# Moving two rounding rests on VectorE in a fused linear-attention and channel-mix kernel

## What was changed

VectorE subtracts xr's rounded half (`rest_xr`) directly after the query feature map, ahead of `normalise(i - 1, 1)`, where it ran behind it and behind the statistics of the next macro-tile. GpSimd waits for this rest before its parity product. ScalarE rounds x (`round_x`) after one chunk copy of the values instead of two, and ahead of the first copy of the sums; the second chunk's copy comes after both. VectorE subtracts the rounded x (`rest_x`) ahead of the second norm (`normal2`), and in the prologue ahead of the residual and the statistics too. The last macro-tile keeps the copy of the sums behind one chunk copy, with three after it. The arithmetic is the same.

```diff
@@ gpsimd
                 run_state(TILES * i - 1)
+                pool.wait_ge(xr_lo_ready, i - 1)
                 parity_q(i)
@@ scalar, prologue
             copy_sums(2)
-            values_for_pairs(1, (0, 1))
+            values_for_pairs(1, (0,))
             round_x(2)
-            values_for_pairs(1, (2,))
+            values_for_pairs(1, (1, 2))
             copy_sums(3)
@@ scalar, loop
                 half_sigmoid(i - 2)
-                values_for_pairs(i, (0, 1))
-                copy_sums(TILES * i)
+                values_for_pairs(i, (0,))
                 if i + 1 < MACROS:
                     round_x(i + 1)
-                values_for_pairs(i, (2, 3) if i == LAST else (2,))
+                    copy_sums(TILES * i)
+                    values_for_pairs(i, (1, 2))
+                else:
+                    copy_sums(TILES * i)
+                    values_for_pairs(i, (1, 2, 3))
                 keep_x2T(i - 1)
@@ vector, prologue
             keep_f(FV)
+            rest_x(2)
             residual1(0)
             statistics2(0)
-            rest_x(2)
             normal2(0)
@@ vector, loop
                 feature_map(i, q_exp, q_relu, phi_q, q_raw_ready, (q_par_ready,), phi_q_ready)
+                rest_xr(i - 2)
                 normalise(i - 1, 1)
                 if i + 1 < MACROS:
                     statistics1(i + 1)
-                rest_xr(i - 2)
                 feature_map(i, k_exp, k_relu, phi_k, k_raw_ready, (pe_ktok,), phi_k_ready)
@@
                 mask_scores(i, 0)
-                normal2(i - 1)
                 if i + 1 < MACROS:
                     rest_x(i + 1)
+                normal2(i - 1)
                 mask_scores(i, 1)
```

## What the kernel has to compute

```python
def block(x):
    h = layernorm(x)                                   # eps 1e-5
    q, k, v = h @ W_q.T, h @ W_k.T, h @ W_v.T          # split into 16 heads of 16
    pq, pk = elu(q) + 1, elu(k) + 1
    # causal: y_i = sum_{j<=i} (pq_i . pk_j) v_j / max(sum_{j<=i} pq_i . pk_j, 1e-6)
    x = x + y @ W_o.T
    h = layernorm(x)
    prev = shift_one_token(h)                          # zeros ahead of the first token
    xr = mu_r * h + (1 - mu_r) * prev
    xk = mu_k * h + (1 - mu_k) * prev
    return x + sigmoid(xr @ F_r.T) * (relu(xk @ F_k.T) ** 2 @ F_v.T)
```

## Where the time went without the edit

| | |
|---|---|
| median of 3 runs | 172.4 us (172.35 to 172.46) |
| profiled execution, its time | 171.98 us |
| its span, slowest core | 170.3 us (cores 169.5 to 170.3) |
| busy: TensorE / VectorE / ScalarE / GpSimd | 92% / 81% / 70% / 37% |
| chain that ended last | PE 72%, DVE 16%, issue 5%, ACT 5%, POOL 1% |
| granted TensorE clock | 0.997 to 1.0 of full |

### One profiled run, no edit

How to read it: one execution, slowest core, us unless ns; L and a number is a source line. 1 busy time by engine, 2 the same in 40 slices (tenths; PEclk the granted TensorE clock), 3 DMA queues, 4 the chain that set the end, 5 groups by cost and what they waited for, 6 DMA issues and landing times.

```text
span 170.3 us, 7412 instructions; the slowest of 8 cores (169.5 to 170.3 us)
## 1 busy us (share of the span) xinstructions
PE 157.0 (92%) x3140; PEld 141.1 (83%) x3140; DVE 137.2 (81%) x367; ACT 118.9 (70%) x300; POOL 62.9 (37%) x76
## 2 busy tenths in 40 slices
PE   5999889978999998999899998999899999989892
PEld 5998778767898897989798997989798999878691
DVE  6589969697999769898689769798789766899853
ACT  8655946857597776977697876968687778943350
POOL 5598364432513263134514262134605250320200
PEclk9999999999999999999999999999999999999999
DMA  4882000020000000210013000300010000101011
GB/s 126 237 247 71 4 4 4 6 65 0 4 0 4 8 2 2 92 39 4 0 34 99 4 0 4 123 6 4 0 62 9 4 0 4 65 4 64 0 64 63
DMA packets 6849, 6.51 MB, mean 38 GB/s; under 512 B 928, under 2 KB 6816, under 8 KB 6816
## 3 DMA queue, kind: packets, MB, share of 16 engines
q1 hardware_dynamic: 6816, 6.03, 11.6%
HBM read 3.93 MB, written 2.10 MB: 35 GB/s over the span
## 4 chain that ended last, share of the span: by engine, by line
PE 72%; DVE 16%; issue 5%; ACT 5%; POOL 1%; POOLq 0%; DVEq 0%; ACTq 0%
PE bank L1114 18%; PE bank L1123 13%; PE bank_scores L1218 6%; PE bank_y L1123 5%; PE bank_y L1254 4%; PE bank_y L1242 4%; PE bank_kv L1197 4%; PE bank_kv L1144 3%; PE bank L1153 3%; PE bank L1285 2%; DVE stats L764 2%; PE bank L1181 2%; DVE xr_lo L905 2%; DVE yn L839 1%; PE bank L1131 1%
## 5 line engine op out<-in xcount | busy, mean ns | idle before, releaser
L521 ACT ACTIVATE v_pair<-bank 32x128 f32<-32x128 f32 x120 | 32.7, 272 | 2.7
L357 POOL TENSOR_TENSOR rstd<-ve,minus_half 128x2 f32<-128x2 f32 x15 | 12.3, 823 | 45.5 <-DVE ve L773 45.4
L364 POOL TENSOR_TENSOR q_par<-phi_q,par_mask 128x1024 f32<-128x1024 f32 x8 | 15.5, 1941 | 12.8 <-DVE phi_q L801 12.0
L514 ACT ACTIVATE v_state<-bank 32x512 f32<-32x512 f32 (+3 forms) x32 | 16.2, 580 | 2.2 <-PE bank L1123 2.1
L387 POOL TENSOR_TENSOR state<-kv_run,pair_mask 128x544 f32<-128x544 f32 x15 | 17.2, 1146 | 1.2
L383 POOL TENSOR_TENSOR kv_run<-kv_raw,kv_run 128x136 f32<-128x136 f32 x13 | 6.9, 530 | 25.9 <-ACT kv_raw L501 20.8
L1114 PE MATMUL bank<-xT_hi,w_hi 128*128 128x256 f32 x64 | 14.4, 305 | 1.4 <-DVE xT_lo L793 1.4
L1218 PE MATMUL bank_scores<-q_par,phi_k 32*32 32x64 f32 x1024 | 13.9, 222 | 0.5 <-issue 0.5
L1218 PEld LDWEIGHTS bank_scores<-q_par,phi_k 32*32 32x32 f32 x1024 | 11.2, 103 | 2.8 <-issue 1.0
L1114 PE MATMUL bank<-xT_hi,w_lo 128*128 128x256 f32 x64 | 12.8, 281 | 0.0
L1114 PE MATMUL bank<-xT_lo,w_hi 128*128 128x256 f32 x64 | 12.7, 280 | 0.0
(11 more groups left out here) (195 smaller groups left out, 448.1 us busy)
## 6 DMA issues: line engine op xcount, KB each, us to landing
x_sb<-in_L_attn_x_dram SPq DMA_DIRECT2D x8, 256.0 KB, 3.8
out_dram<-out_sb SPq DMA_DIRECT2D x7, 256.0 KB, 2.2
w_nat<-in_L_attn_W_q_dram SPq DMA_DIRECT2D x1, 256.0 KB, 3.8
w_nat<-in_L_attn_W_k_dram SPq DMA_DIRECT2D x1, 256.0 KB, 6.1
w_nat<-in_L_attn_W_v_dram SPq DMA_DIRECT2D x1, 256.0 KB, 7.2
w_nat<-in_L_attn_W_o_dram SPq DMA_DIRECT2D x1, 256.0 KB, 7.6
w_nat<-in_L_ffn_W_r_dram SPq DMA_DIRECT2D x1, 256.0 KB, 7.8
w_nat<-in_L_ffn_W_k_dram SPq DMA_DIRECT2D x1, 256.0 KB, 8.0
```

The source lines that it names most:

```text
L357: g.tensor_tensor(out[:, :], ve[:, :], minus_half[:, :], ALU.pow).then_inc(signal, 1)
L364: g.tensor_tensor(q_par[:, m % 2].rearrange("p b g r q -> p (b g) r q"), phi_q[:, :, :].rearrange("p b (g q) -> p (b g) q", q=CHUNK).unsqu ...
L514: a.activation(v_state[rows, m % 2, :, c, :, 0:DH], heads[rows], ACT.Copy).then_inc(v_ready, 1)
L521: a.activation(v_pair[key_rows(slot, c), m % 2, c].rearrange("p t b r s w -> p (t b) r s w")[:, :, :, slot, 0:DH], pairs[c * CHUNK:(c + 1) ...
```

## Measured

New time over old: 0.983, so faster.

The changed kernel takes 169.56 us (median of 4 runs, 169.14 to 169.75) against 172.43 us for the kernel before (172.35 to 172.47, 4 runs). The ratio is 0.983, with a 95% interval from 0.981 to 0.985: 2.9 us less. 170.1 us was forecast, in a range of 169.3 to 171.6.

A forecast was written before the change was run, and what follows sets the result against it. TensorE, busy for 92% of the span, was taken to set the pace. From 172.4 us, 2.9 off for the stops, plus 0.4 for chunk copies and net 0.2 in the first pipelined macro-tile: 170.1 us, range 169.3 to 171.6.

The forecast's parts named there:

- The stop: Four middle macro-tiles: TensorE's one regular stop, for VectorE's xr_lo, would go, 0.7 us each, 2.9 us in all.
- xr's rest would fit into VectorE's idle time: Middle macro-tiles: xr_lo (0.69 us), moved into VectorE's 1.23 us idle, ends near 101.0, before the denominators, without delaying the division.
- GpSimd's wait for the rest costs nothing: Parity product starts some 0.9 us later, ends near 103, long before the scores near 107.6, so costs nothing.
- The loss to the chunk copies: ScalarE copies two chunks between rounding x and the transposed x2, losing its idle time: 0.1 us per macro-tile, 0.4 in all.
- The last stage: The last macro-tile has no statistics in between and was to stay as it is.
- The new order of x: First pipelined macro-tile: the 1.25 us xT_lo wait shrinks, the second norm still holds the following transpose; about 0.6 us won.
- The late division in the first stage: First pipelined macro-tile: xr's rest of 0.69 us ahead of the already late division costs about 0.85 us.
- The strongest way to end slower: Every macro-tile: late xr_hi blocks VectorE, chunk copies hold attention; about 0.2 us lost each, 173.2 us; chance of slower 0.07.

The follow-up runs named there:

- x's part alone: The changed kernel with xr's rest back behind the statistics and no GpSimd wait, so only the order around x differs from the kernel before: 172.67 us against 172.15.

## Afterwards

### Why the prediction was right, and where its terms were off

The main cause: in four middle stages TensorE stood ahead of the gate product until VectorE had made xr's rest (xr_lo, the difference between xr and its rounded half), and the change takes that stop away, 0.99 us in each of the four. With this part alone (and GpSimd's wait for the rest) the kernel took 168.98 us against 172.15; with the other part alone it took 172.67. The two together take 169.56 against 172.43. The stop as a middle stage of the kernel before shows it:

```profile
102.75 0.60 PE L1266 MATMUL bank<-ident,yn 128*128 128x128 f32 x4
...
103.32 0.69 DVE L905 TENSOR_TENSOR xr_lo<-xr,xr_hi 128x512 fp32r<-128x512 f32 x1
...
104.06 0.30 PEld L1123 LDWEIGHTS bank<-f_hi,xr_hi 128*128 128x128 f32 x2 [0.95 <-DVE xr_lo L905]
104.06 0.50 PE L1123 MATMUL bank<-f_hi,xr_hi 128*128 128x256 f32 x2 [0.71 <-DVE xr_lo L905]
```

- **The stop was forecast at 0.7 us each, 2.9 in all; it was worth 0.99 each, 4.0 in all.** The direction was right, the size over a quarter too low. The wait listed on the matmul row is 0.71 us, the one on the weight load in front of it 0.95 (3.8 us in four in the list of waits). The distance from the transposes of yn to the gate product fell from 1.31 us (104.06 - 102.75) to 0.35 (102.31 - 101.96), so the load's row was the better price.
- **That xr's rest would fit into VectorE's idle time and end before the denominators** was right: it ends at 100.20, the denominators start at 100.55, and 0.34 of the 1.23 us of idle time is left.
- **That GpSimd's wait for the rest costs nothing** was right: in a middle stage of the changed kernel the parity product ends at 102.18 us, and the scores that read it start at 105.77. But the forecast didn't see that the change stands or falls with it. Without the wait the kernel takes 178.3 us, 3.5% more than before the change. The parity product then runs beside VectorE's subtraction, which takes 2.42 us instead of 0.69 and holds the division, and in the first stage TensorE's clock fell too on seven of the eight cores.
- **The loss to the chunk copies was forecast at 0.1 us per macro-tile.** The attention products wait 0.20 us behind the last copy, and the way from the transposes of xn ahead of them to those of yn is 0.32 us longer than before (10.14 against 9.82). The transposes of xn come 0.17 us sooner (2.79 against 2.96 us behind the ones before them). So a middle stage is 0.15 us longer with x's part than without it (18.13 against 17.98 us), 0.6 in four. The last stage was forecast to stay as it is; it pays the same, 17.97 before and 18.15 after. Its distance begins behind the transposes of phi_k of the stage before, so that stage's copies count in it, and the attention products wait 0.20 us there too (at 131.15 us). ScalarE's order for the last macro-tile isn't the old one either: the copy of the sums stands behind one chunk copy where it stood behind two.
- **The new order of x was to win 0.6 us ahead of the loop; it won 0.2** (16.87 to 16.65 us in the first stage with x's part alone). Counted from the transposes of xn for macro-tile 2, those behind the second norm start 0.57 us sooner (5.66 against 6.23), close to the forecast. The shift behind them starts 0.52 us sooner (7.07 against 7.59), but meets GpSimd's state product and takes 0.98 instead of 0.69 us, and 0.23 is left.
- **The late division in the first stage was forecast at 0.85 us and cost 0.79**, as the kernel with xr's rest behind the statistics in that stage alone shows (first stage 16.64 against 17.43 us, whole kernel 168.77 against 169.56).

With the measured sizes the sum is -4.0 + 0.6 + 0.2 + 0.8 - 0.2 = -2.6 us, where -2.3 was forecast and -2.9 was measured (the two profiled executions, from which the sizes are read, differ by 2.3: 171.98 and 169.68 us). That the forecast came so close is partly luck, as two errors hid each other: the gain was sized 1.1 us too low, and x's part was taken for a small gain while it costs the kernel about 0.5 us (172.67 against 172.15, ratio 1.0036, interval 1.002 to 1.005). No run parts its two sides, ScalarE's copies and VectorE's order, so what each costs stays open.

The strongest way to end slower that the forecast named was a rounded half that comes late and blocks VectorE, with chunk copies that hold the attention. Both happen, and both are small. In the changed kernel the rounded half ends at 99.48 us (98.85 + 0.63) and the feature map ahead of the rest at 99.42 (98.74 + 0.68), so VectorE stands about 0.1 us until 99.51; it does so in all six stages, and only in the first one no idle time absorbs it. The copies cost the 0.15 us above. The nearer danger was GpSimd's product beside the rest, and the trace of before had its sign. xr's mixing took 1.43 us in a middle stage, beside GpSimd's state product, and 0.88 in the first stage, without it:

```profile
42.98 0.88 DVE L888 SCALAR_TENSOR_TENSOR xr<-shift,mu_r_sb,x2T 128x256 f32<-128x256 f32 x2
...
97.72 1.11 POOL L387 TENSOR_TENSOR state<-kv_run,pair_mask 128x544 f32<-128x544 f32 x1
...
98.07 1.43 DVE L888 SCALAR_TENSOR_TENSOR xr<-shift,mu_r_sb,x2T 128x256 f32<-128x256 f32 x2
```

### What to carry to other kernels

Price a stop of TensorE by the distance between the instructions on both sides of it, before and in a stage that doesn't have it, and not by the matmul's wait alone, which left out 0.28 of 0.99 us here. Before an instruction is moved on VectorE, look at what GpSimd does at the new time: here a subtraction of 0.69 us of two arrays in SBUF that landed on a GpSimd product of 1.89 us came out 1.73 us late, and a wait on GpSimd's side, which had time to spare, bought that back. And change the first stage by itself: an order that wins 1 us in a steady stage cost 0.8 us where the pipeline was still filling, and a kernel with the old order there alone took 168.77 us.

### What the runs showed of the hardware

VectorE's subtraction of two arrays in SBUF all but stopped while GpSimd multiplied: without GpSimd's wait it took 2.42 us instead of 0.69 in all six stages, and in the 1.89 us of the product it got on by about 0.15 us (0.54 were left). GpSimd wasn't slowed, 1.89 us either way. VectorE's statistics, which read one such array, weren't hindered: they took 0.74 us beside the parity product (the changed kernel) and 0.74 alone (a middle stage of the kernel before). The Trainium skill, "GPSIMD Engine Reference", section 1, Specifications, says that GpSimd shares its SBUF interfaces with VectorE, with contention when a VectorE instruction has two SBUF inputs; the runs agree, with 2.42 against 0.69 us.

TensorE's granted clock fell to half, 1.2 instead of 2.4 GHz, in the first stage of the kernel without GpSimd's wait. On the slowest core it fell between 46.0 and 46.5 us, while TensorE stood without a matmul from 44.30 to 47.22, and was full again soon after 53; that cost 2.6 us. Six cores lost 1.5 us (first stage 20.65 to 20.69 us against 19.15); on them the clock still was at 1.00 from 44 to 47 us and fell after that. The eighth kept its full clock behind the same stop of 2.92 us (mean 1.000 against 0.978 to 0.990), and its span was 174.1 us against 175.6 to 176.7. So the longer waits alone explain over 6 of the 8.8 us, and why the cores differ stays open. In the changed kernel TensorE waits 1.20 us at the same place, and the clock stays at 1.00. The Trainium skill, "TensorE: Matmul & The Clock Gate", section "What's actually happening", names the same two levels.
